# Zero-padded helper operands and idle TensorE products in a fused two-layer attention and expert kernel

### Which function is being tuned?

```python
x = x + L0_xattn(layernorm(x), ctx, ...)        # diagonal self-attention, cross-attention to 32 rows, ReLU MLP, three layernorms
x = x + L0_ffn(layernorm(x), ...)               # 8 experts, top 2, out = sum_e comb[e] * (relu(x w1[e] + b1[e]) w2[e] + b2[e])
x = x + L1_xattn(ctx, layernorm(x), mask, ...)  # 8 heads of 64, l2-normed queries and keys, context and latents as keys
x = x + L1_ffn(layernorm(x), ...)               # 32 experts, top 6 in 4 of 8 groups, SiLU gate, and a shared expert
```

### Which lines change?

Tiles of 16 or 64 rows get 128, and the added rows are zeroed by GpSimd at the start. VectorE zeroes a tile `idle_src`; TensorE multiplies it with itself (128 rows, 512 columns, fp16) into a free PSUM bank at nine places, 12, 4, 3, 4, 3, 6, 5, 2 and 16 times. The load of `sel0`, and the loads behind it, wait for the zeroing.

```diff
+SPINS = [12, 4, 3, 4, 3, 6, 5, 2, 16]
 ORDER_TEXT = """
-    own.x_stats other.x_stats set.fold_w own.x_norm other.x_norm set.fold_bias own.x_turn set.context_kv other.x_turn
-    set.ctx_stats own.fold other.fold own.n1_norm set.query_keys set.ctx_norm set.bias_halves set.consts own.n1_turn
+    set.spin/0 own.x_stats other.x_stats set.fold_w own.x_norm other.x_norm set.fold_bias set.spin/1 own.x_turn set.context_kv other.x_turn
+    set.ctx_stats own.fold other.fold own.n1_norm set.query_keys set.spin/2 set.ctx_norm set.bias_halves set.consts own.n1_turn
...
-    other.scores other.probs own.probs_turn set.ctx_scaled own.ca own.n2_norm set.split/1 set.ctx_halves set.split/4
+    set.spin/3 other.scores set.spin/4 other.probs own.probs_turn set.ctx_scaled own.ca own.n2_norm set.split/1 set.ctx_halves set.split/4
...
-    own.n3_norm other.n2_turn set.b2_parts set.split/0 own.y_norm other.lin1 set.shift set.split/6 own.y_turn
+    own.n3_norm other.n2_turn set.b2_parts set.split/0 own.y_norm set.spin/5 other.lin1 set.spin/6 set.shift set.split/6 own.y_turn
+    set.spin/7
...
-    late.wo_first late.attn/18 set.split/10 set.split/11 late.wo late.no_norm set.split/12 late.z_norm late.z_turn
+    late.wo_first late.attn/18 set.split/10 set.split/11 late.wo set.spin/8 late.no_norm set.split/12 late.z_norm late.z_turn
...
-        comb1T = sb("comb1T", [PARTS * E1, SH], F16)
+        comb1T = sb("comb1T", [P, SH], F16)
...
+        idle_src = sb("idle_src", [P, 512], F16)
...
-        b2p, b2_low = sb("b2p", [PARTS * E0, P], F16), sb("b2_low", [PARTS * E0, P], F16)
-        sel0 = sb("sel0", [PARTS * E0, E0 * P], F16)
-        sel1 = sb("sel1", [PARTS * E1, EP * P], F16)
+        b2p, b2_low = sb("b2p", [P, P], F16), sb("b2_low", [PARTS * E0, P], F16)
+        sel0 = sb("sel0", [P, E0 * P], F16)
+        sel1 = sb("sel1", [P, EP * P], F16)
...
-        ones = sb("ones", [2 * QUAD, P], F16)
-        bias_rows = sb("bias_rows", [2 * QUAD, 2 * P + H0 * M], F16)
+        ones = sb("ones", [P, P], F16)
+        bias_rows = sb("bias_rows", [P, 2 * P + H0 * M], F16)
...
-            sp.dma_start(sel0[:, :], sel0_in).then_inc(small_in, 16)
+            sp.wait_ge(zeroed, 2)
+            sp.dma_start(sel0[0:PARTS * E0, :], sel0_in).then_inc(small_in, 16)
...
-            def set_up(name):
-                if name == "fold_w":
+            def set_up(name, k=0):
+                if name == "spin":
+                    to = {5: bank(0, SA), 6: bank(0, SA), 7: bank(0, SA), 8: bank(1, RS)}.get(k, bank(0, SB_))
+                    if k == 0:
+                        pe.wait_ge(idle_ready, 1)
+                    if k == 3:
+                        pe.wait_ge(ctx_feat, 1)
+                    for _ in range(SPINS[k]):
+                        mm(to, idle_src[:, 0:P], idle_src[:, :], start=True, stop=True)
+                elif name == "fold_w":
...
-                       b2p[:, :].unsqueeze(1).broadcast_to([PARTS * E0, NT, P]), start=True, stop=False)
+                       b2p[:, :].unsqueeze(1).broadcast_to([P, NT, P]), start=True, stop=False)
...
+            g.memset(sel0[:, :], 0.0)
+            g.memset(b2p[:, :], 0.0)
+            g.memset(comb1T[:, :], 0.0)
+            g.memset(sel1[:, :], 0.0).then_inc(zeroed, 1)
...
+            v.memset(idle_src[:, :], 0.0).then_inc(idle_ready, 1)
```

More of the change, by code:

```diff
@@ L369, in two_layer_kernel @@
             "sim_psum", "exp_done", "pv_done", "group_psum", "arow_ready", "aT_psum", "aT_ready", "sig_ready"))
-        lno_ready, b2_split = sem("lno_ready"), sem("b2_split")
+        lno_ready, b2_split, idle_ready = (sem(n) for n in ("lno_ready", "b2_split", "idle_ready"))
         g_psum, u_psum, w1_psum, silu_ready, u_copied, early_gated, u_gated, act_ready, ffn_psum, y_ready = (
@@ L406, in _ @@
             sp.dma_start(slab[IN_G], slabs_in[IN_G]).then_inc(slab_in[IN_G], 16)
-            sp.dma_start(sel1[:, :], sel1_in).then_inc(small_in, 16)
+            sp.dma_start(sel1[0:PARTS * E1, :], sel1_in).then_inc(small_in, 16)
             sp.dma_start(slab[IN_D], slabs_in[IN_D]).then_inc(slab_in[IN_D], 16)
@@ L734, in _ @@
                 if stream == SETUP:
-                    set_up(step[0])
+                    set_up(*step)
                 elif stream == LATE:
@@ L880, in late @@
                     act.wait_ge(gate_psum[LATE], WEIGHTS)
-                    copy(comb1T[:, :], bank(0, TR).bitcast(F16)[0:PARTS * E1, 0:SH]).then_inc(combT_ready, 1)
+                    copy(comb1T[0:PARTS * E1, :], bank(0, TR).bitcast(F16)[0:PARTS * E1, 0:SH]).then_inc(combT_ready, 1)
                 elif name == "gate_up":
@@ L1094, in set_up @@
                     dve.wait_ge(small_in, SMALL_IN)
-                    two_parts([b2p[:, :], b2_low[:, :]], b2[:, :]).then_inc(b2_split, 1)
+                    two_parts([b2p[0:PARTS * E0, :], b2_low[:, :]], b2[:, :]).then_inc(b2_split, 1)
                 elif name == "ctx_rows1":
```

### What does the profiler show before the change?

One profiled execution on the slowest core, in us unless ns is written; L12 is line 12 of the kernel. 1 busy time (PEld: TensorE's weight loads), 2 busy tenths in 40 slices (PEclk: granted clock), 3 DMA queues, 4 the chain that ended last, 5 costly groups with the idle time before them and its releaser, 6 DMA issues.

```text
span 161.9 us, 2350 instructions; the slowest of 8 cores (157.2 to 161.9 us)
## 1 busy us (share of the span) xinstructions
PE 131.7 (81%) x813; PEld 96.2 (59%) x813; DVE 86.6 (54%) x286; ACT 73.4 (45%) x148; POOL 60.1 (37%) x84
## 2 busy tenths in 40 slices
PE   0389998796966999969599899999940687999993
PEld 0174533694753766735476778899930454677772
DVE  1486546745489498976967262002026493345552
ACT  3010341525244145538674899877760383222210
POOL 3225205539849234735465009600173352300000
PEclk9999999999978999999969999999999576999999
DMA  4996999000000000000000000000000000000000
GB/s 96 294 318 213 318 310 319 13 0 0 6 0 1 0 0 6 0 2 0 0 4 0 0 0 4 0 0 0 4 0 0 0 0 0 2 4 0 2 0 32
DMA packets 2092, 7.89 MB, mean 49 GB/s; under 512 B 544, under 2 KB 1104, under 8 KB 1696
## 3 DMA queue, kind: packets, MB, share of 16 engines
q1 hardware_dynamic: 1744, 7.64, 14.9%
q10 hardware_dynamic: 336, 0.10, 0.4%
HBM read 7.61 MB, written 0.13 MB: 48 GB/s over the span
## 4 chain that ended last, share of the span: by engine, by line
PE 59%; DVE 25%; ACT 5%; issue 5%; DMA 3%; POOL 2%; SPq 0%; DVEq 0%
PE PS L622 9%; PE PS L493 7%; PE PS L728 7%; DVE s_X L1228 4%; DVE s_nrm L1134 3%; PE PS L435 3%; DMA s_X<-x 3%; PE PS L437 3%; PE PS L436 3%; PE PS L516 3%; DVE s_stat L1123 3%; PE PS L424 3%; PE PS L722 2%; PE PS L676 2%; PE PS L677 2%
## 5 line engine op out<-in xcount | busy, mean ns | idle before, releaser
L958 POOL TENSOR_TENSOR s_rstd<-s_ve,s_mhalf 128x2 f32<-128x2 f32 x14 | 10.0, 711 | 24.2 <-DVE s_ve L1129 24.1
L863 ACT ACTIVATE s_pr<-PS,s_shift,s_rnk 128x256 f32<-128x256 f32 x32 | 16.2, 562 | 3.6 <-PE PS L677 3.4
L622 PEld LDWEIGHTS PS<-s_vt,s_pr 128*128 128x128 f32 x128 | 15.8, 192 | 1.1 <-issue 0.3
L622 PE MATMUL PS<-s_vt,s_pr 128*128 128x65 f32 x128 | 16.4, 271 | 0.1
L886 ACT ACTIVATE s_er<-PS 128x256 f32<-128x256 f32 x17 | 6.5, 384 | 14.8 <-PE PS L437 14.8
L424 PE MATMUL PS<-s_slab,s_nrm 128*128 128x128 f32 x22 | 6.0, 365 | 8.9 <-DVE s_nrm L1134 8.8
L728 PE MATMUL PS<-s_slab,s_pr 128*128 128x128 f32 x68 | 11.9, 301 | 0.0
L580 PE MATMUL PS<-s_slab,s_er 128*128 128x128 f32 x64 | 11.9, 311 | 0.0
L805 ACT ACTIVATE s_er<-PS,s_slab 128x256 f32<-128x256 f32 x16 | 7.4, 470 | 9.9 <-PE PS L437 9.9
L951 POOL TENSOR_SCALAR s_gbuf<-s_gbuf 128x512 f32<-128x512 f32 (+1 forms) x9 | 5.4, 600 | 16.4 <-ACT s_gbuf L744 15.9
L973 POOL TENSOR_TENSOR s_nnk<-s_ssk,s_mhalf 128x8 f32<-128x8 f32 x4 | 6.9, 1713 | 11.9 <-DVE s_ssk L1256 11.7
(11 more groups left out here) (228 smaller groups left out, 322.4 us busy)
## 6 DMA issues: line engine op xcount, KB each, us to landing
s_gbuf<-slab SPq DMA_DIRECT2D x1, 2176.0 KB, 19.4
s_slab<-slab SPq DMA_DIRECT2D x1, 1360.0 KB, 22.1
s_slab<-slab SPq DMA_DIRECT2D x1, 1024.0 KB, 12.0
s_slab<-slab SPq DMA_DIRECT2D x1, 768.0 KB, 8.0
s_RW<-rows SPq DMA_DIRECT2D x1, 532.0 KB, 6.2
s_slab<-slab SPq DMA_DIRECT2D x1, 516.0 KB, 9.5
s_slab<-slab SPq DMA_DIRECT2D x1, 404.0 KB, 4.5
s_X<-x SPq DMA_DIRECT2D x2, 128.0 KB, 3.8
```

The costliest lines, as they stand in the source:

```text
L622: last = mm(PV[g][t][:, h % HG * DV:(h % HG + 1) * DV], both(pr[:, n % SLOTS, :], j)[:, tile(t)], vt[:, 2 * kp + j, h, :], start=False, st ...
L863: last = nc.scalar.activation(both(pr[:, k % SLOTS, :], j), both(SIM[SIM_BANK[k]], j), ACT.Exp, bias=shift[:, :], scale=rnk[:, hf, t, hd:h ...
L958: g.tensor_tensor(rstd[:, s, :], ve[:, s, :], mhalf[:, 0:NT], ALU.pow).then_inc(rstd_ready[s], 1)
```

### How fast was the old version?

| | |
|---|---|
| Time, median of 3 runs (lowest to highest) | 164.92 us (164.08 to 165.32) |
| Profiled execution: its time, its span | 163.68 us, 161.9 us |
| Busy share of the span: TensorE, VectorE, ScalarE, GpSimd | 81%, 54%, 45%, 37% |
| Chain that ended last, by engine | TensorE 59%, VectorE 25%, ScalarE 5%, issue 5% |
| TensorE granted clock, 126.4 to 131.4 us | 0.50 |
| TensorE granted clock, 134.6 to 138.8 us | 0.59 |
| TensorE granted clock, 138.8 to 144.0 us | 1.00 |
| TensorE granted clock shown, 5.7 to 36.0 us | 1.00 |
| DMA busy share, 20 to 28 us | 0.98 to 1.00 |

### Faster or slower?

Run time went down by 7.6%.

The changed kernel took 152.57 us (median of 4 runs, 151.97 to 152.77) against 164.69 us for the kernel before on the same chip: ratio 0.924, 95% interval 0.909 to 0.939, 12.1 us less. A second time, beside the experiments, it took 151.45 us against 162.59 us (0.931, 0.924 to 0.937). Some executions of any of these kernels fall into a slower state; they count in the medians but not in the ratios and intervals, so a ratio can differ a little from the quotient of two medians.

What follows compares the result with a forecast made beforehand. TensorE was taken to bound three stretches that the change touches. 164.9 - 5 - 3.2 - 1 - 1.5 - 0.5 = 153.7 us, raised to 155.5 us for other waits; 150.5 to 160.5 us in 8 of 10 cases.

Steps and rivals of the forecast that it cites:

- the first stage: From about 9 to 33 us: full pace takes 10 to 12 us off TensorE; 5 us counted, as VectorE has 17 us.
- the helpers of the last stage: Last stage: padding removes the gaps around 16 helpers on the path, saving 3.2 us.
- behind the output product: TensorE waits 5.22 us; sixteen idle products take about 3.5 us of it; turn, routing product and first experts gain 1.5 us.
- near 45 us: The idle products near 45 us give 0.5 us.
- What a short helper costs: Last stage: a 64-row helper loses about 0.1 us on each side, 0.2 us per helper; padding should remove it.
- The helpers of the first experts: First experts: padding the same 16 helpers, which share the path with VectorE, saves 1 us.
- The holding: First stage: after twelve idle products bring 2.4 GHz, the next fourteen hold it over the waits.
- half pace from 9 to 33 us: TensorE busy almost without a break there; four 128x128 fp32 products take 1.22 us, against 0.71 us in the last stage.
- The discount: Whole kernel: some of the summed saving turns into other waits, so 153.7 us became 155.5 us.

### Why was the prediction right, and where its reasons fell short?

The forecast was 155.5 us, 150.5 to 160.5; measured were 152.57 us against 164.69 us before. It was added up from five savings: 5 us in the first stage, 3.2 us for the helpers of the last stage, 1 us for those of the first experts, 1.5 us behind the output product and 0.5 us near 45 us, 11.2 us in all. 12.1 us were saved, and 11.1 us in a second comparison.

**The main cause is the padding.** With the padding and no idle product the kernel took 154.88 us against 162.75 us of the kernel before: 7.9 us of the 11 to 12 us. With the idle products and no padding it took 157.72 us, 5.0 us less. With both it took 151.45 us (162.59 us before it on that chip).

**What a short helper costs: right in kind, too small.** The prediction read 0.2 us per 64-row helper, 0.1 us on each side. The round of the last stage went from 1.51 to 1.21 us: 0.3 us each. The weight loads show where they go. First the kernel before, then the changed one (PEld is the load of the stationary operand):

```profile
144.11 0.27 PE L437 MATMUL PS<-s_xh,s_gbuf 128*128 128x256 f16 x1
144.31 0.09 PEld L722 LDWEIGHTS PS<-s_comb1T,s_sel 64*128 64x128 f16 x1 [0.21 <-issue]
144.31 0.28 PE L722 MATMUL PS<-s_comb1T,s_sel 64*128 64x256 f16 x1
144.52 0.52 PEld L728 LDWEIGHTS PS<-s_slab,s_pr 128*128 128x128 f32 x4
144.52 0.71 PE L728 MATMUL PS<-s_slab,s_pr 128*128 128x128 f32 x4
145.07 0.27 PE L435 MATMUL PS<-s_xh,s_gbuf 128*128 128x256 f16 x1
...
145.82 0.28 PE L722 MATMUL PS<-s_comb1T,s_sel 64*128 64x256 f16 x1
```

```profile
138.70 0.27 PE L441 MATMUL PS<-s_xh,s_gbuf 128*128 128x256 f16 x1
138.70 0.10 PEld L735 LDWEIGHTS PS<-s_comb1T,s_sel 128*128 128x128 f16 x1
138.81 0.27 PE L735 MATMUL PS<-s_comb1T,s_sel 128*128 128x256 f16 x1
138.81 0.53 PEld L741 LDWEIGHTS PS<-s_slab,s_pr 128*128 128x128 f32 x4
138.92 0.61 PE L741 MATMUL PS<-s_slab,s_pr 128*128 128x128 f32 x4
139.37 0.27 PE L439 MATMUL PS<-s_xh,s_gbuf 128*128 128x256 f16 x1
...
140.02 0.27 PE L735 MATMUL PS<-s_comb1T,s_sel 128*128 128x256 f16 x1
```

With 128 rows each load runs 0.11 us ahead, while the product before it streams. The 64-row helper's load, and that of the products behind it, stand in the rows only at their own start. That makes 0.1 us on each side of the helper, and the third tenth lies in the four products behind it: 0.55 us to the next product before, 0.45 us after. The Trainium skill ("TensorE: Matmul & The Clock Gate", section "Step-by-step: what each phase is for") says that TensorE pulls a weight load ahead of running products when their row groups don't conflict or when the load goes to the background weight buffer. The 128-row rows agree, with their 0.11 us; which of the two it is they don't tell. That a short operand loses the pull-ahead is what these traces add.

The last stage shrank from 21.0 us to 17.5 and 17.7 us in the two runs, 3.3 to 3.5 us where 3.2 were forecast. The forecast took 16 helpers at 0.2 us; measured are 0.3 us in 12 rounds of the stage, less 0.27 us that TensorE then waits for VectorE ahead of its last products. So the agreement of the two numbers is partly luck.

**The helpers of the first experts: right.** The prediction gave 1 us for 16 helpers, as VectorE shares the path. A round there went from 1.18 to 0.88 us, but TensorE then waits for VectorE (0.54 and 0.62 us in front of two rounds), and little of it is left: on cores that kept the clock throughout, the first experts took 31.9 us in the changed kernel (one core 32.8 us) and 32.7 us with the idle products and no padding, so the padding is worth 0.8 us there.

**The first stage: size right, cause incomplete.** The prediction gave 5 us to the idle products: twelve bring the 2.4 GHz before the real work starts, and the next fourteen hold it over the waits. The stage (from the first transposition to the first layer's MLP) did shrink, from 26.5 us to 21.6 and 21.9 us. The idle products can do that: without the padding they bring it to 22.4 us. But the padding, to which the prediction gave nothing here, does it as well: without idle products it brings the stage to 22.0 us, and with the 64-row bias rows put back it is 26.5 us again. Twelve idle products ahead of the work, beside the padding, took 155.27 us where the padding alone took 154.88 us.

The holding did not come as forecast either. In the four kernels with the fourteen products, 13 of 32 cores show the clock at 0.50 from about 11 or 17 us on, for 3.4 or 6.8 us. With the padding, the cores that lost it near 17 us needed 22.8 to 23.4 us for the stage, the others 21.6 to 22.2 us; without the padding it was 24.0 to 24.4 us against 22.4 us. The core of the changed kernel's page, its slowest, is one of them. Here are two products of 512 columns on that core, and the same two on a core of the same run that kept the clock:

```profile
18.49 1.92 PE L483 MATMUL PS<-s_slab,s_ctx_nT 128*128 128x512 f32 x2
...
17.53 1.02 PE L483 MATMUL PS<-s_slab,s_ctx_nT 128*128 128x512 f32 x2
```

Both cores had waited for VectorE twice just before, 1.00 and 0.82 to 0.83 us. What decides between them was not found.

Two things are in the padding's 4.5 us. The gaps: at half pace a pair of products with its helper takes 0.64 instead of 0.94 us (four times), a wider one 1.07 instead of 1.45 us (two times), and at full pace 0.62 instead of 0.84 us (two times). That is 2.4 us, an estimate from these rows. The rest comes with the clock. With the gaps closed TensorE was at full pace by 15.5 us; with the 64-row bias rows it was busy without a break from 9 us on, and full pace came at 22.95 us on the slowest core. Behind that stands VectorE, busy 14.17 of the 16 us from 9 to 25 us with the idle products alone, and 13.2 to 14.5 us with the padding alone. So the gains don't add up: 4.5 and 4.1 us alone, 4.6 to 4.9 us together.

The forecast read half pace from 9 to 33 us off the slowest core, and only that core has it. On the seven others of the kernel before, products between 18 and 27 us already run at full pace (0.81 to 0.84 us from one wide product to the next, where that core needs 1.47 us).

The Trainium skill ("TensorE: Matmul & The Clock Gate", section "What's actually happening") says that "the default state is throttled, and activity releases the throttle." The trace agrees: behind twelve idle products the first two 128x128 fp32 products take 0.49 us at 6.48 us; without them, in the kernel before, they take 0.80 us at 5.74 us. But busy records alone don't tell when: with the 64-row bias rows and no idle products they fill all of the 13.95 us from 9 to 22.95 us, at half pace.

**The idle products near 45 us: too small.** The prediction gave them 0.5 us. What goes with the idle products is the clock at the start of the first layer's experts. In the four kernels without the seven places of idle products between 7 and 45 us, all 32 cores show a fallen clock between 44 and 52 us; in the four with them, 7 of 32. No run leaves out those near 45 us alone, so it is not shown that these are the ones that hold it. Inside one run of the changed kernel the price can be read. Cores 0, 1 and 7 kept the clock and took 31.9 us from the first expert product to attention, core 3 kept it too and took 32.8 us; cores 2, 4, 5 and 6 lost it and took 33.5 us. So 1.6 us hang on it. The windows of cores 0 and 4:

```profile
core 0: us, PE busy (x) PEld busy (x) DVE busy (x) ACT busy (x) POOL busy (x), PEclk, DMA share, GB/s
44.00:48.00 4.00, 3.07 (x26) 2.63 (x25) 3.28 (x16) 1.39 (x4) 3.32 (x3) 1.00 0.00 0
...
core 4: us, PE busy (x) PEld busy (x) DVE busy (x) ACT busy (x) POOL busy (x), PEclk, DMA share, GB/s
44.00:48.00 4.00, 3.11 (x18) 2.77 (x18) 2.83 (x13) 0.99 (x3) 2.80 (x3) 0.69 0.00 0
```

This stretch holds most of what the idle products add to the padding: 34.9 us became 31.9 to 33.2 us in it, and 154.88 us became 151.45 us as a whole.

**Behind the output product: a third of it.** The prediction gave the sixteen 1.5 us: the turn (a transposition), the routing product and the first experts of the second layer. The stretch from the turn to the routing weights went from 8.2 us to 7.7 and 7.6 us, and without the sixteen it is 8.2 us: 0.5 to 0.6 us are theirs. What failed is the rest. Behind that stretch TensorE waits again, for the picks (the choice of the experts), and longer than before, probably as it is through with its work earlier (2.40 us on the core of the page, 1.87 us on that of the page before); on this core it comes back at half pace:

```profile
126.84 0.42 PE L713 MATMUL PS<-s_id,s_part 128*64 128x128 f16 x2 [2.40 <-DVE s_part L1058]
127.19 0.39 PE L439 MATMUL PS<-s_xh,s_gbuf 128*128 128x256 f16 x1
127.37 0.42 PE L440 MATMUL PS<-s_xl,s_gbuf 128*128 128x256 f16 x1
```

A core then needs 2.7 to 3.3 us to its first down product instead of 1.8 us; this befell 3 of 8 cores in one run of the changed kernel and 6 of 8 in the other (before, 3 of 8 took 3.5 to 3.7 us and the others 2.2 us). The sixteen don't reach over this second wait, and the time counts the slowest core. The kernel without the sixteen took 152.01 us against 162.75 us, the same ratio of 0.931 as the changed kernel's 151.45 us against 162.59 us, so a worth of the sixteen in the time was not shown.

**The discount, and luck in the sum.** The terms summed to 153.7 us, and 1.8 us were added for "other waits". The discount was not needed: the measured saving is that of the terms, or 0.9 us above it. That the sum came out is partly luck: what failed to come behind the output product (about 1 us) came back near 45 us (about 1 us or more).

### What carries over to other kernels?

Where TensorE is the limit, look at the distance of two starts around every small helper product: if the weight load stands at the product's own start, zero rows up to 128 may be cheaper than the few rows it has. Close such gaps first; here that raised the clock by itself, and idle products ahead of the work then bought nothing more. Idle products went with a gain where TensorE waits just before a stretch that it bounds, and showed none in the time where another wait follows in which the clock falls again.

### What did the runs show of the hardware?

- The granted clock in the records is no proof in the first stretch of a run: on the core of the page it says 1.00 from 5.7 to 36 us in the kernel before, while four 128x128 fp32 products take 1.22 us there and 0.71 us later. The Trainium skill ("TensorE: Matmul & The Clock Gate", section "Seeing it yourself") warns not to trust these records fully event by event, and these rows agree. The distance of two starts (0.21 against 0.11 us for 256 fp16 columns) decides.
- A 64-row operand between 128-row ones cost 0.3 us per use at full pace in the last stage, 0.2 to 0.3 us at full pace in the first, and 0.3 to 0.4 us at half pace; a 16-row one cost 0.3 us in the first experts (a round of 1.18 instead of 0.88 us). The 64-row operand's own weight load is as short as a full one (0.09 against 0.10 us).
- The same program on eight cores loses the clock on some cores and not on others (0.69 and 1.00 between 44 and 48 us, in one run), which goes with 1.6 us. What decides it was not found.
